# Statistics of 36 node groups computed in the edge stage, with more of those groups' feed-forward operands split

## The diff under test

Four things are changed. (1) The statistics of the first 36 groups (means, variances and both inverse roots) are computed in the edge stage: three groups behind each of the edge periods 14 to 22 and nine behind period 24, in falling order of groups, with x loaded then (and again in the node stage, except for the last six loads); the roots of all 36 are formed at the end by one square root on ScalarE, a reciprocal and a Newton step on VectorE. (2) In the node stage of these groups the statistics and the power are left out; bg2 is added to h on VectorE and not by the matmul; chunks 2 and 3 of the hidden layer are split too (rounding on VectorE, rest of chunk 2 on GpSimd, of chunk 3 on VectorE) and the down order is 0 1 2 3. (3) Index and first attribute loads go through ScalarE's queue, and gathers wait for the whole steps of src only. (4) In each edge step four operations for `same_before` become one product with the diagonal blocks of `same`.

```diff
+        READY = 36
+        READY_BEHIND = {14: 3, 15: 3, 16: 3, 17: 3, 18: 3, 19: 3, 20: 3, 21: 3, 22: 3, 24: 9}
-        hT_hi = sb("hT_hi", [P, SPLIT, ROWS], f32r)
-        hT_lo = sb("hT_lo", [P, SPLIT, ROWS], f32r)
+        hT_hi, hT_lo = same[0], same[1]
...
+        def down_order(g):
+            return (0, 1, 2, 3) if is_ready(g) else DOWN_ORDER
+        def ready_turn(r):
+            return group(READY - 1 - r)
...
# sync: x for the statistics
-            for q in range(XN):
-                load_x(group(q))
+            for r in range(READY):
+                if r >= XN:
+                    sp.wait_ge(r_raw1, r - XN + 1)
+                    sp.wait_ge(r_u, r - XN + 1)
+                g = ready_turn(r)
+                sp.dma_start(xn[g.slot(XN)][:, :, :], rows_of(x, g)).then_inc(x_in[g.slot(XN)], 16)
...
# gpsimd: no power for these groups, and the rest of chunk 2
-                if norm:
+                if norm and not is_ready(norm):
...
+                if mlp and is_ready(mlp):
+                    g = mlp
+                    pool.wait_ge(n_hi2, g.done())
+                    if g.low >= 1:
+                        pool.wait_ge(n_used, g.done(HC, back=1) - 1)
+                    nc.gpsimd.tensor_tensor(hT_lo[:, 2, :], hT[:, 2, :], hT_hi[:, 2, :].bitcast(f32), ALU.subtract).then_inc(n_lo2, 1)
...
# scalar: u for the statistics, one square root for all groups
+            def ready_u(r):
+                g = ready_turn(r)
+                act.wait_ge(r_neg, r + 1)
+                if r >= 2:
+                    act.wait_ge(r_raw2, r - 1)
+                for j in range(TILES):
+                    last_u = nc.scalar.activation(u[g.slot(2)][:, j, :], xn[g.slot(XN)][:, j, :], ACT.Relu, bias=neg_all[:, g.low, j:j + 1])
+                last_u.then_inc(r_u, 1)
+            ready_steps(edge_period, ready_u)
+            act.wait_ge(r_var, READY)
+            nc.scalar.activation(root_all[:, :, :], var_all[:, :, :], ACT.Sqrt).then_inc(r_root, 1)
...
# vector, edge step
-                        nc.vector.scalar_tensor_tensor(out=same_before[k][0:parts, i, 0:parts], in0=dst_row[0:parts, i, 0:parts],
-                                                       scalar=dst_f[0:parts, s, i:i + 1], in1=before[0:parts, 0:parts],
-                                                       op0=ALU.is_equal, op1=ALU.mult)
...
+                    nc.vector.tensor_tensor(same_before[k][0:parts, :, 0:parts], own,
+                                            before[0:parts, 0:parts].rearrange("p (o q) -> p o q", o=1).to_broadcast([parts, TILES, parts]), ALU.mult).then_inc(es_same, 1)
...
# vector, statistics of one group
+            def ready_stat(r):
+                g = ready_turn(r)
+                dve.wait_ge(x_in[g.slot(XN)], 16 * (r // XN + 1))
+                for j in range(TILES):
+                    last_raw = nc.vector.bn_stats(raw1[:, j, :], xn[g.slot(XN)][:, j, :])
+                last_raw.then_inc(r_raw1, 1)
+                if r >= 1:
+                    ready_u_stat(r - 1)
+                dve.wait_ge(r_raw1, r + 1)
+                nc.vector.nop(nofuse=True)
+                for j in range(TILES):
+                    last_mv = nc.vector.bn_aggr(mv1[:, j, :], raw1[:, j, :])
+                last_mv.then_inc(r_mv1, 1)
+                if r >= 1:
+                    ready_u_aggr(r - 1)
...
# vector, node stage
+                if mlp and 1 <= mlp.low <= READY:
...
+                    nc.vector.tensor_copy(hT_hi[:, 3, :], hT[:, 3, :]).then_inc(n_hi3, 1)
+                    dve.wait_ge(n_hi3, g.done())
+                    nc.vector.tensor_tensor(hT_lo[:, 3, :], hT[:, 3, :], hT_hi[:, 3, :].bitcast(f32), ALU.subtract).then_inc(n_lo3, 1)
...
+                if gin and is_ready(gin):
+                    dve.wait_ge(n_h, gin.done())
+                    h_flat = h[gin.slot(2)][:, :, :].rearrange("p j f -> p (j f)")
+                    nc.vector.tensor_tensor(h_flat, h_flat, bg2_tiles[:, :], ALU.add).then_inc(n_hb, 1)
...
+                    nc.vector.tensor_copy(hT_hi[:, 2, :], hT[:, 2, :]).then_inc(n_hi2, 1)
...
# tensor, down projection and second GIN product
+                if c >= SPLIT and is_ready(g):
+                    pe.wait_ge((n_lo2, n_lo3)[c - SPLIT], g.done())
+                    nc.tensor.matmul(ps_y[:, :], wf2_hi[:, c, :], hT_hi[:, c, :], start=first, stop=False)
+                    nc.tensor.matmul(ps_y[:, :], wf2_lo[:, c, :], hT_hi[:, c, :], start=False, stop=False)
+                    nc.tensor.matmul(ps_y[:, :], wf2_hi[:, c, :], hT_lo[:, c, :], start=False, stop=last).then_inc(n_used, 1)
...
-                    nc.tensor.matmul(ps_g[:, :], ones[:, :], bg2_parts[:, :], start=True, stop=False)
+                    if not is_ready(g):
+                        nc.tensor.matmul(ps_g[:, :], ones[:, :], bg2_parts[:, :], start=True, stop=False)
```

More of the change, by code:

```diff
@@ L116, in gnn_layer @@
         wf2 = sb("wf2", [P, HC, P])
-        wf2_hi = sb("wf2_hi", [P, SPLIT, P], f32r)
-        wf2_lo = sb("wf2_lo", [P, SPLIT, P], f32r)
+        wf2_hi = sb("wf2_hi", [P, HC, P], f32r)
+        wf2_lo = sb("wf2_lo", [P, HC, P], f32r)
+        bg2_tiles = sb("bg2_tiles", [P, ROWS])
         LEAD = 16
@@ L155, in gnn_layer @@
         XR, XN, TB = 4, 6, 4
+        READY = 36
+        READY_BEHIND = {14: 3, 15: 3, 16: 3, 17: 3, 18: 3, 19: 3, 20: 3, 21: 3, 22: 3, 24: 9}
+        assert READY % XN == 0 and sum(READY_BEHIND.values()) == READY and READY < GROUPS
+        var_all = sb("var_all", [P, READY, 2 * TILES])
+        root_all = sb("root_all", [P, READY, 2 * TILES])
+        guess_all = sb("guess_all", [P, READY, 2 * TILES])
+        r_all = sb("r_all", [P, READY, 2 * TILES])
+        neg_all = sb("neg_all", [P, READY, TILES])
+        mv2_all = sb("mv2_all", [P, READY, TILES, 2])
         xn = [sb(f"xn{k}", [P, TILES, P]) for k in range(XN)]
@@ L206, in gnn_layer @@
         bf1_folded, parts_ready, fill_ready, table_filled = sem("bf1_folded"), sem("parts_ready"), sem("fill_ready"), [sem(f"table_filled_{k}") for k in range(FR)]
-        last_set, index_in, edge_in, gathered = sem("last_set"), sem("index_in"), [sem(f"edge_in_{k}") for k in range(ER)], [sem(f"gathered_{k}") for k in range(GR)]
+        es_equal, last_in, dst_in, last_set, index_in, edge_in, gathered = sem("es_equal"), sem("last_in"), sem("dst_in"), sem("last_set"), sem("index_in"), [sem(f"edge_in_{k}") for k in range(ER)], [sem(f"gathered_{k}") for k in range(GR)]
         es_raw, es_mv, es_neg, es_u, es_raw2, es_mv2 = (sem(n) for n in ("es_raw", "es_mv", "es_neg", "es_u", "es_raw2", "es_mv2"))
@@ L213, in gnn_layer @@
         scattered = sem("scattered")
+        r_raw1, r_mv1, r_neg, r_u, r_raw2, r_mv2, r_var, r_root, r_guess, r_half, r_off, r_done = (sem(f"r_{n}") for n in ("raw1", "mv1", "neg", "u", "raw2", "mv2", "var", "root", "guess", "half", "off", "done"))
+        n_hb, n_hi3, n_lo3, n_hi2, n_lo2 = (sem(n) for n in ("n_hb", "n_hi3", "n_lo3", "n_hi2", "n_lo2"))
         x_in, tab_in, stored = [sem(f"x_in_{k}") for k in range(XN)], [sem(f"tab_in_{k}") for k in range(TB)], sem2("stored")
@@ L235, in group, with is_ready, own, x_count @@
             return Turn(q, 12, lap, low)
+        def is_ready(g):
+            return g.low < READY
+        def down_order(g):
+            return (0, 1, 2, 3) if is_ready(g) else DOWN_ORDER
+        def own(g, back=0):
+            return g.done(back=back) - READY
+        def x_count(g):
+            return g.done_in_slot(XN) + (0 if g.low < XN else 0) + 16 * (READY // XN - 1)
+        def ready_turn(r):
+            return group(READY - 1 - r)
         def parts_of(s):
@@ L245, in edge_turns, with ready_steps @@
                 period(*(t + k if 0 <= t + k < STEPS else None for k in (2, 1, 0)))
+        def ready_steps(period, stage):
+            r = 0
+            for t in range(-2, STEPS):
+                period(*(t + k if 0 <= t + k < STEPS else None for k in (2, 1, 0)))
+                for r in range(r, r + READY_BEHIND.get(t, 0)):
+                    stage(r)
+                r += t in READY_BEHIND
         def node_turns(eng, period):
@@ L363, in gather_x @@
                 if s == 0 and j == 0:
-                    pool.wait_ge(index_in, 16 * 4)
+                    pool.wait_ge(index_in, 16)
+                if s == STEPS - 1 and j == 0:
+                    pool.wait_ge(last_in, 16)
                 if s >= GR and j == 0:
@@ L397, in low_part @@
                 if g.low >= 1:
-                    pool.wait_ge(n_used, g.done(HC, back=1) - (HC - 1 - DOWN_ORDER.index(c)))
+                    pool.wait_ge(n_used, g.done(HC, back=1) - (HC - 1 - down_order(g.after(-1)).index(c)))
                 nc.gpsimd.tensor_tensor(hT_lo[:, c, :], hT[:, c, :], hT_hi[:, c, :].bitcast(f32), ALU.subtract).then_inc(n_gelu_lo, 1)
@@ L439, in _ @@
         def _(act):
+            whole = (STEPS - 1) * ROWS
```

(122 more changed lines are left out.)

43 lines of the change are left out of this document (23 added, 20 removed).

## What the kernel has to compute

```python
h = relu(layernorm(x))                     # no gain, eps 1e-5
xn = layernorm(h) * g1 + b1
msg = relu(xn[src] + edge_attr)
aggr = segment_sum(msg, dst, 50000)
z = (1 + eps_gin) * xn + aggr
x2 = h + relu(z @ Wg1 + bg1) @ Wg2 + bg2
xn2 = layernorm(x2) * g2 + b2
out = x + x2 + gelu(xn2 @ Wf1 + bf1) @ Wf2 + bf2
```

## Baseline

| quantity | value |
|---|---|
| time, median of 3 runs | 1268.66 us (1267.34 to 1269.78) |
| profiled execution: time / span | 1267.12 us / 1265.4 us |
| busy: PE, DVE, ACT, POOL | 1081.8, 1063.1, 900.9, 1083.7 us |
| DVE busy at 20 to 180 us (8 slices of 20 us) | 17.73 to 19.85 us of 20 |
| DVE busy at 200 to 280 us (4 slices) | 8.50 to 8.60 us of 20 |
| POOL busy at 200 to 280 us (4 slices) | 16.34 to 16.65 us of 20 |
| first load of the table by the node stage | 353.95 us |
| PE busy at 400 to 1100 us | 700 us, less 0.5 |
| four BATCH_NORM_STATS2 of one tile each, DVE | 0.86 us as one piece |
| one scatter of 128 rows, POOL | 1.55 to 1.8 us, landing 3.3 us |

### One profiled run, no edit

How to read it: one execution, slowest core, us unless ns; L and a number is a source line. 1 busy time by engine, 2 the same in 40 slices (tenths; PEclk the granted TensorE clock), 3 DMA queues, 4 the chain that set the end, 5 groups by cost and what they waited for, 6 DMA issues and landing times.

```text
span 1265.4 us, 23888 instructions
## 1 busy us (share of the span) xinstructions
PE 1081.8 (85%) x5766; PEld 869.8 (69%) x5766; DVE 1063.1 (84%) x5129; ACT 900.9 (71%) x1967; POOL 1083.7 (86%) x1095
## 2 busy tenths in 40 slices
PE   1877764354049999999999999999999999999998
PEld 1877764354037777777777777777777777777775
DVE  3999983437069999999999999999999999999992
ACT  1333321112049999999999999999999999999995
POOL 5777888886659999999999999999999999999995
PEclk7888897666569999999999999999999999999999
DMA  8996443333321222222222222222222223222310
GB/s 289 410 373 138 72 62 51 38 40 30 27 65 65 88 89 88 86 90 86 91 85 92 85 91 86 92 84 93 85 92 76 101 76 101 76 101 76 101 59 34
DMA packets 79309, 125.31 MB, mean 99 GB/s; under 512 B 16333, under 2 KB 30285, under 8 KB 79170
## 3 DMA queue, kind: packets, MB, share of 16 engines
q1 hardware_dynamic: 58636, 105.31, 24.1%
q0 software_dynamic: 17600, 13.12, 7.4%
q10 hardware_dynamic: 2934, 5.35, 1.3%
HBM read 65.29 MB, written 58.46 MB: 98 GB/s over the span
## 4 chain that ended last, share of the span: by engine, by line
PE 69%; POOL 11%; DVE 8%; issue 6%; DMA 3%; ACT 1%; SPq 0%; DVEq 0%; POOLq 0%; ACTq 0%
PE ps_h L902 21%; PE ps_y L917 13%; POOL aggregate_table L383 10%; PE ps_g L963 7%; PE ps_zy L884 7%; PE ps_y L912 4%; PE ps_y L913 4%; PE ps_y L914 4%; PE ps_x L884 3%; DMA aggregate_table<-sums,where_i 2%; PE ps_a L948 2%; PE ps_a L950 2%; PE ps_a L949 2%; PE ps_g L960 2%; POOL xs L369 1%
## 5 line engine op out<-in xcount | busy, mean ns | idle before, releaser
L496 ACT ACTIVATE hT<-ps_h,bf_all 128x512 f32<-128x512 f32 x392 | 271.2, 693 | 2.2 <-PE ps_h L902 1.1
L399 POOL TENSOR_TENSOR hT_lo<-hT,hT_hi 128x512 fp32r<-128x512 f32 x196 | 245.8, 1273 | 3.6 <-ACT hT_hi L501 3.6
L429 POOL TENSOR_SCALAR xn<-x,neg,r 128x128 f32<-128x128 f32 x392 | 196.4, 513 | 20.1 <-POOL r L423 20.1
L416 POOL TENSOR_TENSOR r<-var,neg_half 128x8 f32<-128x8 f32 x98 | 162.0, 1653 | 53.1 <-DVE var L770 53.1
L383 POOL DMA_INDIRECT aggregate_table<-sums,where_i x100 | 161.2, 1612 | 49.5 <-issue 28.5
L917 PE MATMUL ps_y<-hT,wf 128*128 128x512 f32 x392 | 200.4, 593 | 1.3 <-ACT hT L496 1.3
L902 PE MATMUL ps_h<-xT_hi,wf_hi 128*128 128x512 f32 x392 | 172.0, 439 | 0.6 <-DVE xT_lo L753 0.6
L827 DVE SCALAR_TENSOR_TENSOR z<-w,r,tab 128x128 f32<-128x128 f32 x392 | 124.2, 375 | 42.7 <-DMA tab<-aggregate_table 42.1
L902 PE MATMUL ps_h<-xT_hi,wf_lo 128*128 128x512 f32 x392 | 154.9, 395 | 0.0
L902 PE MATMUL ps_h<-xT_lo,wf_hi 128*128 128x512 f32 x392 | 154.0, 393 | 0.0
L501 ACT ACTIVATE hT_hi<-ps_h,bf_all 128x512 fp32r<-128x512 f32 x196 | 134.3, 685 | 0.0
(11 more groups left out here) (125 smaller groups left out, 2739.7 us busy)
## 6 DMA issues: line engine op xcount, KB each, us to landing
aggregate_table<-fill_rows SPq DMA_DIRECT2D x25, 1024.0 KB, 12.5
xn<-x_dram SPq DMA_DIRECT2D x98, 256.0 KB, 3.0
tab<-aggregate_table SPq DMA_DIRECT2D x98, 256.0 KB, 2.8
out_dram<-y SPq DMA_DIRECT2D x98, 256.0 KB, 2.0
attr<-edge_attr_dram ACTq DMA_DIRECT2D x20, 256.0 KB, 2.9
aggregate_table<-sums,where_i POOLq DMA_INDIRECT x100, 3.4
attr<-edge_attr_dram SPq DMA_DIRECT2D x4, 256.0 KB, 5.2
xs<-x_dram,src_i POOLq DMA_INDIRECT x64, 6.2
```

What stands on the lines that cost most here:

```text
L399: nc.gpsimd.tensor_tensor(hT_lo[:, c, :], hT[:, c, :], hT_hi[:, c, :].bitcast(f32), ALU.subtract).then_inc(n_gelu_lo, 1)
L416: nc.gpsimd.tensor_tensor(r12[k][:, :], var12[k][:, :], neg_half[:, :], ALU.pow).then_inc(n_r12, 1)
L429: last_xn2 = nc.gpsimd.tensor_scalar(xn2[g.slot(2)][:, j, :], x2[g.slot(2)][:, j, :], neg3[:, j:j + 1], r3[:, j:j + 1], ALU.add, ALU.mult)
L496: nc.scalar.activation(hT[:, c, :], ps_h[c % 3][:, :], ACT.Gelu, bias=bf1_all[:, c:c + 1]).then_inc(n_gelu, 1)
```

## Forecast, written ahead of the run

The prediction took TensorE to bound the node stage and GpSimd's scatters to set the edge stage's end. Node-stage gain, later z, extra loads and earlier indices: -14.5 + 4 + 1 - 2 = -11.5 us, giving 1257 us, range 1244 to 1271.

## Timing with the edit

Change in run time: +6.5%.

The changed kernel takes 1350.86 us (median of four runs, 1348.96 to 1357.04) against 1268.58 us before (four runs as well): the ratio is 1.065, with a 95% interval of 1.0628 to 1.0672, or 82 us slower. Forecast were 1257 us and a gain. The profiled execution of the changed kernel was its slowest, 1357.04 us with a span of 1355.3 us.

What follows compares the result with a forecast made beforehand.

Steps and rivals of the forecast that it cites:

- TensorE bounds the node stage.: Node stage before the change: TensorE busy all 200 us from 700 to 900 us, 8.97 us a group.
- The statistics end near 350 us and the first z comes 4 us later.: Edge stage: VectorE's statistics end near 350 us, weight preparation near 358, so the first z comes some 4 us after 356.6.
- 1 us lost to the extra loads: Edge stage: the extra 9 MB of loads may slow GpSimd's scatters by 1 us.
- 2 us given back by the earlier indices: Edge stage: the earlier start of the indices gives back 2 us.
- The strongest counter-case of the forecast: Edge stage: statistics cost 4 us a group, node stage starts 29 us late against 19 us gained, ending at 1278 us.
- Three split matmuls cost 0.71 us, and the bias 0.24 us.: TensorE's down products: two split chunks save 0.30 us and the bias 0.24, 0.54 us a group, 19.5 us for 36.
- Three engines run within 5% of each other with more handovers; I expect 0.4 us a group to be left.: Node stage: TensorE's period would be 8.43 us, near ScalarE and GpSimd; 0.4 us a group stays gained, 14.5 us.
- a small discount for handovers: Node stage: of 0.54 us a group saved on TensorE, 0.4 us is expected to be left.

## Afterwards

### Why the prediction was wrong

The main cause of the 82 us is that the change turned slack between engines into loops of waits. From the first z (the sum that a group's first product needs) to the z of group 36 a group took 11.07 us instead of 8.94 us, and in the steady stretch 11.33 us instead of 9.05, with every engine partly idle. Over the 36 groups the difference is 76.5 us, where 0.4 us a group, 14.5 us in all, was forecast as a gain. TensorE no longer set the time: it waited for rests of hidden chunks that GpSimd and VectorE form.

- **"TensorE bounds the node stage."** Right for the kernel before: 200 of 200 us busy (a group took 9.05 us there, not quite the 8.97 of the forecast). It does not outlive the change. From 500 to 700 us TensorE is busy 167.5 us.
- **"The statistics end near 350 us and the first z comes 4 us later."** Right in size, with the wrong last wait. The last of them ended near 347.1 us, the weights were prepared at 357.5 us where 358 was forecast, and z came at 361.2 against 356.6 us. But the last thing that z waited for was the table and so the scatters, which the forecast had ending 1 us earlier (1 us lost to the extra loads, 2 us given back by the earlier indices; no run shows either term). The first load of the table, which waits for the last scatter, was issued 4.4 us later than before in this execution, and 1.4 to 10.9 us later in the seven profiled executions with this edge stage; what delays the scatters stays open. With the statistics moved, and order, bias and splits as before, the kernel took 1271.1 us, 2.3 us more than before. The strongest counter-case of the forecast, that the statistics are late, did not happen; the loss came from a place it did not name.
- **"Three split matmuls cost 0.71 us, and the bias 0.24 us."** Right as durations: in the changed kernel three split matmuls took 0.70 us behind another product and 0.78 to 0.96 us behind a wait. But with the statistics moved and only the bias on VectorE the kernel took 1267.5 us, 3.5 us less than with the bias matmul, not 8.5, and a group took 8.93 us instead of 9.04, 0.11 us less and not 0.24: even this small step was not paid in full. And in the changed kernel TensorE's busy time did not fall at all, 9.5 us a group against 9.05, with matmuls started anew behind waits and a granted clock of 0.95.
- **"Three engines run within 5% of each other with more handovers; I expect 0.4 us a group to be left."** This is the step that failed. It added busy times (GpSimd trades 1.65 for 1.27 us, ScalarE keeps 8.3) and took a small discount for handovers. It had no term at all for what the node stage gives VectorE: two roundings, a rest and the bias addition in place of the statistics. VectorE was busy for 9.9 us a group, which is already more than the old period, and part of that is time in which its operations were held up beside GpSimd's. But even this does not reach the new 11.33 us; the order of the work on in-order engines sets it, and the forecast followed no chain of waits from one period to the next.

Two loops were shown. The first is made by the down order 0 1 2 3. Chunk 0 is multiplied ahead of the transposes of xn2, and needs a rest that GpSimd forms after the next group's xn2: xT_hi, xT_lo, statistics, bias, variance, power, xn2, rest of chunk 0, down 0, transposes, xT_hi, 9.99 us with the float32 chunks 2 and 3 kept and the bias on VectorE. Order and bias can be set apart by four kernels, all with the statistics moved and chunks 2 and 3 float32:

| | bias on TensorE | bias on VectorE |
|---|---|---|
| order 2 3 0 1 | 1271.1 us (9.04 us a group) | 1267.5 us (8.93) |
| order 0 1 2 3 | 1281.8 us (9.40) | 1308.5 us (10.00) |

The bias on VectorE gains 3.5 us with the old order and costs 26.7 us with the new one, where its 0.68 us stands in the loop (the median of that addition there). The two times with the new order are of one run each, and 4.9 us of their difference lie ahead of the node stage; the 36 groups themselves differ by 21.5 us. The same operation is harmless or dear by where it stands.

The second loop, of two periods, is made by the splits. They add 42.4 us on top (1308.5 to 1350.9 us; 44.7 us between the first z and the z of group 36). Their VectorE operations stand ahead of xT_lo and of y, both of which others wait for, and depend on gelus that come late; the rest of chunk 2 is the last thing GpSimd does in a period. One round is 22.7 us on average for two groups. Taking chunk 0 out of the place before the transposes while all four chunks stay split did not help (1365.4 us, 11.37 us a group), though the rest of chunk 0 was what TensorE waited for most, 22.9 of 32.5 idle us. With chunk 3 alone split on VectorE, chunk 2 a float32 product and first in the order, the kernel still took 1302.5 us, through a two-period loop of 19.4 us. So there is a loop behind each of these parts, and cutting one leaves the next. Which share of the 42 us belongs to chunk 2 and which to chunk 3 on top of the new order was not tried, nor was an arrangement that gains from the splits.

A further cost of the splits is read from traces, not isolated by a run: rounding and rest read one and two operands from SBUF, the on-chip memory that GpSimd's operations use too, on VectorE while GpSimd computes. The rest of chunk 3 took 1.67 us (median of 36, 1.65 to 1.68) where a subtraction of that size from PSUM, where matmul results lie, takes 0.69 us; this is 1 us of VectorE's order in every period, in front of xT_lo.

### What to carry to other kernels

In a software pipeline whose engines are all over 90% busy, price a change by the loops it closes. Follow each new wait through the in-order queues until it returns to its own operation, add the durations and divide by the periods it spans; if that exceeds the present period, the work saved on the busiest engine is lost. Keep an operand that is ready early, like the float32 chunk here, ahead of anything that the next stage waits for. Before moving an operation to a less busy engine, ask what stands behind it in that engine's order: 0.7 us of bias addition was worth 3.5 us gained in one place and over 20 us lost in another. And add up the new busy time of every engine, not only of those that bound before.

### What the runs showed of the hardware

VectorE's and GpSimd's operations on SBUF hold each other up. The kernel with only chunk 3 split shows both cases. First VectorE and then GpSimd, in the timeline near the start of its node stage: the rounding (L877) runs beside GpSimd's addition L441 and takes 1.64 us, where the shortest of the changed kernel's takes 0.41; the rest (L879) begins at 390.62, when that addition has ended (390.30), and takes 0.69 us.

```profile
388.95 1.64 DVE L877 CAST same<-hT 128x512 fp32r<-128x512 f32 x1 [1.49 <-ACT hT L556]
390.62 0.69 DVE L879 TENSOR_TENSOR same<-hT,same 128x512 fp32r<-128x512 f32 x1
```

```profile
389.00 1.30 POOL L441 TENSOR_TENSOR res<-xn,x 128x512 f32<-128x512 f32 x1
```

In a later period of the same kernel the roles are changed (VectorE, then GpSimd): the rounding takes 0.51 us, and the rest 1.66 us, ending about 0.6 us after GpSimd's rests do (536.28); GpSimd's next addition takes 1.74 us instead of 1.30.

```profile
534.63 0.51 DVE L877 CAST same<-hT 128x512 fp32r<-128x512 f32 x1 [0.85 <-ACT hT L556]
535.17 1.66 DVE L879 TENSOR_TENSOR same<-hT,same 128x512 fp32r<-128x512 f32 x1
536.76 0.68 DVE L892 TENSOR_TENSOR xT_lo<-ps_x,xT_hi 128x512 fp32r<-128x512 f32 x1
```

```profile
533.57 2.71 POOL L432 TENSOR_TENSOR same<-hT,same 128x512 fp32r<-128x512 f32 x2
536.24 1.74 POOL L441 TENSOR_TENSOR res<-xn,x 128x512 f32<-128x512 f32 x1
```

The operation looks blocked until the other's end and then runs at its own speed. xT_lo, whose first operand is in PSUM, keeps 0.68 us beside GpSimd's addition. The Trainium skill, page "SBUF — State Buffer", section "SBUF: two separate sides", calls the port pair that VectorE and GpSimd share an exclusive lock held for the whole instruction, taken by a VectorE operation with two SBUF inputs when GpSimd reads SBUF; this case's trace agrees with 0.69 us alone and 1.66 us behind it.

The granted clock was 0.95 on average from 500 to 700 us in the changed kernel: mostly 1.00 (2.4 GHz), with short falls to 0.50 (1.2 GHz), as at 513 to 514 us, after TensorE had been busy for 3.08 of the 5 us from 505 to 510 us. From 530 to 535 us it was busy for only 2.75 us of 5, and 1.00 stayed. From 900 to 1100 us, where TensorE was full, it was 1.00 throughout. The variant that multiplied chunk 0 later kept 1.00 from 500 to 700 us, with TensorE busy for 162.6 of 200 us, and had the same period.
